# Two feed-forward stages rewritten as 64 slots each, with the quantiser's trials of the first moved to GpSimd

## What was changed

The function for both feed-forward stages is written anew. Weights come as 32 pieces of 128 x 512: six are turned before the first slot, the other 26 in the 16 slots of the first pass, at most two in each. All four passes are one row of 64 slots without loops; a slot holds an up product, a down product of two slots earlier, and at set slots the turn of a row of the next pass (slots 5, 7, 9, 11 of a pass) and the tail of a row of the pass before (slots 4, 6, 8, 10 of the next pass). The first pieces of both stages are loaded while the stage before still runs. The sum leaves PSUM through ACT and not DVE. In fs the quantiser keeps its four chunks (the cross attention keeps six), but 11 of the 16 trials of a chunk now run on POOL, five on DVE, with three error tiles in turn. The semaphores of the early pieces, here and in mha, are no longer taken from the pool of used ones.

```diff
 NKV_CHUNKS = 6
+FFN_CHUNKS = 4
+FFN_ON_DVE = (2, 5, 8, 11, 14)
...
+        qz = Quantiser(ph, ctx, t["L1_ffn_w_fc"], w_fc_q, 16 - NC, NC, on_pool=True, depth=2, on_dve=FFN_ON_DVE) if signed else None
...
+        order = [("u", 0), ("u", 1)] + [("d", 0, r) for r in range(KC)]
+        pieces_in = {}
+        for m in range(HC):
+            own = ([("d", 1 + m // 4, m % 4)] if m < 12 else []) + ([("u", m + 2)] if m < 14 else [])
+            pieces_in[m] = [len(order) + k for k in range(len(own))]
+            order += own
+        NP = len(order)
+        number = {piece: k for k, piece in enumerate(order)}
+        bank_of_first = [bank[n] for n in (2, 3, 4, 5, 6, 7, 0, 1, 6, 7)]
+
+        turns = {HC * (g - 1) + 5 + 2 * j: 4 * g + j for g in range(1, BG) for j in range(G)}
+        tails = {HC * (g + 1) + 4 + 2 * j: 4 * g + j for g in range(BG - 1) for j in range(G)}
+        tails.update({NS + 2 + j: 4 * (BG - 1) + j for j in range(G)})
+        last_tail = 4 * (BG - 1)
+        norms = {m + (2 if e < last_tail else 1): e for m, e in tails.items()}
...
+        def early():
+            for s_, n in old_raw:
+                sp.wait_ge(s_, n)
+            for m in range(PR):
+                load_piece(m)
+
+        def quant_at(m):
+
+            return m
...
         def do_pe():
-            w["turn"]()
-            w["ready"]()
-            g.start_pe()
-            pe.sem_inc(hlo.sem, 2)
-            pe.sem_inc(used.sem, ring)
-
...
+                last.then_inc(w_turned.sem, 1)
+
+            def up(m):
+                g, c = divmod(m, HC)
+                since(pe, activated, m - 2)
+                if g == 0:
+                    since(pe, w_done, number["u", c])
+                if c == 0:
+                    since(pe, x_lo, 4 * g + 3)
...
+            def down(m):
+                g, c = divmod(m, HC)
+                since(pe, h_lo, m)
+                if g == 0:
+                    since(pe, w_done, number["d", c // 4, 3])
                 for f in range(KC):
-                    key = ("y", f)
...
-            with pe.Fori(0, g.iters) as i:
-                g.turn_x(i)
-            ...
-                for c in range(HC + 2):
-                    if c < HC:
-                        up(i, c)
-                    if c >= 2:
-                        down(i, c - 2)
-                g.tail_pe(i)
...
+            for m in range(6):
+                turn_piece(m, bank_of_first[m])
+            for e in range(4):
+                if e >= 2:
+                    since(pe, w_done, 2 + e)
+                turn_x(e, bank_of_first[6 + e])
+            for m in range(NT):
+                if m < NS:
+                    up(m)
+                for k in pieces_in.get(m, []):
+                    if order[k][0] == "d":
+                        since(pe, w_done, max(n for n in range(k) if order[n][0] == "d"))
+                        since(pe, x_lo, 3)
+                        turn_piece(k, tail_bank)
+                    else:
+                        since(pe, w_done, max(n for n in range(k) if order[n][0] == "u"))
+                        since(pe, x_lo, max([3] + [e for n, e in turns.items() if n < m]))
+                        turn_piece(k, aux_bank)
+                if 2 <= m < NS + 2:
+                    down(m - 2)
+                if m in turns:
+                    e = turns[m]
+                    if e < 8:
+                        since(pe, w_done, max(n for k in range(m + 1) for n in pieces_in.get(k, [0])))
+                    since(pe, x_lo, e - 1)
+                    turn_x(e)
+                if m in tails:
+                    turn_back(tails[m])
...
+
+            def piece_hi(m, from_):
+                since(act, w_turned, m)
+                nc.scalar.activation(target(m, 0), from_[:].rearrange("p (c d) -> p c d", c=4),
+                                     ACT.Sign if signed else ACT.Copy).then_inc(w_hi.sem, 1)
...
+            for m in range(NT):
+                if m < NS:
+                    since(act, up_full, m)
+                    since(act, h_lo, m - 2)
+                    if signed:
+                        nc.scalar.activation(v[m % 2][:], h_bank[m % 2][:, 0:N], ACT.Relu,
+                                             scale=small["us"][:, m % HC:m % HC + 1]).then_inc(activated.sem, 1)
+                    else:
+                        nc.scalar.activation(v[m % 2][:], h_bank[m % 2][:, 0:N], ACT.Relu).then_inc(activated.sem, 1)
+                if m < NS:
+                    since(act, activated if signed else squared, m)
+                    g, c = divmod(m - HR, HC)
+                    if c < HC - 1:
+                        since(act, used, (HC - 1) * g + c)
+                    else:
+                        since(act, y_full, KC * g + KC - 1)
+                    copy_hi(hh[m % HR][:], v[m % 2][:]).then_inc(h_hi.sem, 1)
+                    for k in pieces_in.get(m, []):
+                        piece_hi(k, tail_bank if order[k][0] == "d" else aux_bank)
+                if quant_at(m) is not None:
+                    for i in range(NC):
+                        if 0 <= quant_at(m) - 16 * i - 3 < 16:
+                            qz.square(i, quant_at(m) - 16 * i - 3)
+                if m % HC == 1 and m > HC:
+                    g = m // HC - 1
+                    for f in range(KC):
+                        since(act, y_full, KC * g + f)
...
+                            nc.scalar.activation(yT[:, f, :], y_bank[f][:, 0:N], ACT.Copy, scale=out_scale[:, f:f + 1])\
+                                .then_inc(y_out.sem, 1)
...
+                if m in turns:
+                    turned_hi(turns[m])
...
+                if m < NS and not signed:
+                    since(dve, activated, m)
+                    nc.vector.tensor_tensor(v[m % 2][:], v[m % 2][:], v[m % 2][:], ALU.mult).then_inc(squared.sem, 1)
+                if not signed:
+                    for k in pieces_in.get(m, []):
+                        piece_lo(k, tail_bank if order[k][0] == "d" else aux_bank)
+                if m < NS:
+                    since(dve, h_hi, m)
+                    sub_lo(hl[m % HR][:], v[m % 2][:], hh[m % HR][:]).then_inc(h_lo.sem, 1)
+                if quant_at(m) is not None:
+                    for i in range(NC):
+                        k = quant_at(m) - 16 * i
+                        if k in (0, 1):
+                            qz.before(i, (k,))
+                        if 0 <= k - 2 < 16 and k - 2 in qz.on_dve:
+                            qz.dve_unit(i, k - 2)
+                        if 0 <= k - 4 < 16:
+                            qz.sum_up(i, k - 4)
+                        if 20 <= k < 24:
+                            qz.after(i, (k - 20,))
+                if m in turns:
+                if m in norms and norms[m] < last_tail:
+                    normalise(norms[m])
+                if m in tails:
+                    add_rows(tails[m])
+                if m in norms and norms[m] >= last_tail:
+                    normalise(norms[m])
...
+            for m in range(NT):
+                if quant_at(m) is not None:
+                    for i in range(NC):
+                        k = quant_at(m) - 16 * i
+                        if 0 <= k < 16 and k not in qz.on_dve:
+                            qz.pool_trial(i, k)
...
+        finish(ph, dict(early=early, sp=do_sp, pe=do_pe, act=do_act, dve=do_dve, pool=do_pool),
+               [(s_.sem, s_.upto(s_.events - 1)) for s_ in out_in] + ([qz.stored()] if signed else []))
```

More of the change, by code:

```diff
@@ L1949, in ffn @@
         ctx, G = ExitStack(), 4
+        N, BG = G * S, B // G
+        NS = HC * BG
+        NT = NS + 10
         parts = 1 if signed else 2
+        HR = 3
         wu = [sb(f"{ph}_wu{s}", [P, KC, HID], F32R, ctx) for s in "hl"[:parts]]
         wd = [sb(f"{ph}_wd{s}", [P, HC, D], F32R, ctx) for s in "hl"[:parts]]
[L1954 to L1963, removed]
         small, small_load, small_wait = small_loads(ph, ctx, [
@@ L1975, in ffn @@
[L1975 to L1984, removed]
@@ L1986, in do_sp @@
-        def do_sp():
-            if not signed:
-                w["first"]()
-            w["rest"]()
+        xt = [sb(f"{ph}_xt{n}", [P, KC, 2, N], F32R, ctx) for n in range(2)]
+        v = [sb(f"{ph}_v{n}", [P, N], F32, ctx) for n in range(2)]
+        hh, hl = ([sb(f"{ph}_h{s}{n}", [P, N], F32R, ctx) for n in range(HR)] for s in "hl")
+        yT = sb(f"{ph}_yT", [P, KC, N], F32, ctx)
+        stats, mv, var, rstd = ([sb(f"{ph}_{c}{n}", [S, k], F32, ctx) for n in range(2)]
+                                for c, k in (("stats", 6), ("mv", 2), ("var", 1), ("rstd", 1)))
@@ new lines, in ffn @@
+        quarter = lambda n: raw[n // 4][:, n % 4 * 512:(n % 4 + 1) * 512]
+        if signed:
+            raw_piece = [quarter(n) for n in range(8)]
+            x = [sb(f"{ph}_x{n}", [S, D], F32, ctx)[:] for n in range(2)]
+            res = [sb(f"{ph}_res{n}", [S, D], F32, ctx)[:] for n in range(4)]
```

(173 more changed lines are left out.)

78 lines of the change are left out of this document (45 added, 33 removed).

## What the kernel has to compute

```python
# first block: weights are signs
h = relu((x @ sign(up_weight).T) * up_scale)
x = layernorm(x + (h @ sign(down_weight).T) * down_scale * output_scale)
# second block: weights are quantised in blocks of 64, 16 scales tried for each block
base = max(amax(abs(wb)), 1e-8) / 15
for s in linspace(0.4, 1.0, 16):
    deq = clip(round(wb / (base * s)), -15, 15) * base * s
    err = sum((deq - wb) ** 2)          # the scale with the least err is kept
h = relu(x @ w_fc_q.T) ** 2
x = layernorm(x + h @ w_proj_q.T)
```

## Baseline

| | |
|---|---|
| time before, median of 3 runs | 3420.49 us (3419.67 to 3423.7) |
| profiled execution, its time and its span | 3424.33 us, 3422.6 us |
| busy in the span: PE, DVE, ACT, POOL | 84%, 64%, 49%, 42% |
| fs: first weight transpose, first product of pass 1 and of pass 2 | 1542.56, 1588.23, 1662.92 us |
| fs: last store issued, next stage's first PE work | 1886.09, 1892.19 us |
| fq: first weight load issued, first weight transpose, first product of pass 1 and of pass 2 | 3039.68, 3045.18, 3085.42, 3168.66 us |
| fq: last product, last store issued | 3405.12, 3416.04 us |
| POOL's four operations of a trial in the stage mh, mean | 639, 669, 641, 1333 ns |
| one tile's relu, high copy (ACT), low part (DVE) in fs | 577, 538, 575 ns |

### Profiler output for the unedited kernel

One profiled execution on the slowest core, in us unless ns is written; L12 is line 12 of the kernel. 1 busy time (PEld: TensorE's weight loads), 2 busy tenths in 40 slices (PEclk: granted clock), 3 DMA queues, 4 the chain that ended last, 5 costly groups with the idle time before them and its releaser, 6 DMA issues. The chain is left out here.

```text
span 3422.6 us, 50078 instructions
## 1 busy us (share of the span) xinstructions
PE 2870.3 (84%) x16144; PEld 2552.0 (75%) x16144; DVE 2186.4 (64%) x4362; ACT 1663.6 (49%) x4231; POOL 1454.3 (42%) x1793
## 2 busy tenths in 40 slices
PE   5699999658999999967777799999999846659998
PEld 4588888647888888856766688888888835548898
DVE  3468887546878887753677476777676857653333
ACT  1156666306888777624333455566565523332211
POOL 0067777304666673110000477888878920000000
PEclk9899999768999999988988899999999967779999
DMA  3544555244333333323111312212111133330110
GB/s 127 185 140 149 156 153 168 89 121 137 113 110 108 110 104 115 107 64 109 35 35 47 119 53 92 76 37 84 58 62 52 39 103 92 93 130 17 29 30 28
DMA packets 217239, 314.16 MB, mean 92 GB/s; under 512 B 47554, under 2 KB 113190, under 8 KB 214918
## 3 DMA queue, kind: packets, MB, share of 16 engines
q1 hardware_dynamic: 217030, 311.57, 29.4%
HBM read 215.15 MB, written 96.37 MB: 91 GB/s over the span
## 5 line engine op out<-in xcount | busy, mean ns | idle before, releaser
L923 POOL TENSOR_TENSOR mh_quant_d<-mh_quant_a,mh_quant_d 128x512 f32<-128x512 f32 x208 | 277.2, 1333 | 17.4
L998 ACT ACTIVATE mh_quant_d<-mh_quant_d 128x512 f32<-128x512 f32 x256 | 159.8, 624 | 120.6 <-POOL mh_quant_d L923 120.6
L901 DVE TENSOR_REDUCE mh_quant_err<-mh_quant_d 128x8 f32<-128x512 f32 x256 | 173.5, 678 | 37.6 <-ACT mh_quant_d L998 35.8
L1643 PE MATMUL bank<-ga_eT,ga_v 128*128 128x400 f32 (+1 forms) x384 | 169.8, 524 | 25.9 <-DVE ga_zl L1829 25.8
L917 POOL TENSOR_SCALAR mh_quant_d<-mh_quant_a 128x512 f32<-128x512 f32 x208 | 133.0, 639 | 133.7 <-DVE mh_quant_err L901 84.0
L1600 PE MATMUL bank<-ga_xt,ga_wqh 128*128 128x400 f32 x512 | 177.1, 408 | 1.6 <-DVE ga_xt L163 1.6
L1793 ACT ACTIVATE ga_e<-ga_e,ga_nm 100x361 f32<-100x361 f32 x256 | 152.9, 597 | 36.7 <-DVE ga_nm L1888 35.1
L1916 POOL TENSOR_TENSOR ga_qrs<-ga_qms,minus_half 100x4 f32<-100x4 f32 x64 | 68.1, 1063 | 228.6 <-DVE ga_qms L1823 228.6
L2098 DVE TENSOR_TENSOR fq_v<-fq_v 128x400 f32<-128x400 f32 x64 | 36.8, 576 | 198.7 <-ACT fq_v L2071 198.7
L1882 DVE SCALAR_TENSOR_TENSOR ga_e<-bank,ga_qrs,ga_mask 100x361 f32<-100x361 f32 x256 | 151.3, 591 | 18.6 <-PE bank L169 17.5
L1789 ACT ACTIVATE ga_e<-ga_e,ga_rs 100x361 f32<-100x361 f32 x256 | 152.8, 597 | 17.4 <-DVE ga_rs L1870 17.4
(11 more groups left out here) (432 smaller groups left out, 10557.9 us busy)
## 6 DMA issues: line engine op xcount, KB each, us to landing
keys_turned<-kv_kt SPq DMA_DIRECT2D x16, 1448.0 KB, 5.9
ga_kt<-keys_turned SPq DMA_DIRECT2D x64, 362.0 KB, 3.0
ga_xt<-x_turned SPq DMA_DIRECT2D x48, 400.0 KB, 4.9
mh_xt<-x_turned SPq DMA_DIRECT2D x48, 400.0 KB, 4.5
qkv<-m_rows SPq DMA_DIRECT2D x16, 1000.0 KB
kv_rows<-qkv SPq DMA_DIRECT2D x50, 320.0 KB, 3.4
kv_ctx<-in_ctx SPq DMA_DIRECT2D x32, 256.0 KB, 5.1
values<-kv_v SPq DMA_DIRECT2D x16, 512.0 KB, 4.2
```

The lines of the kernel that those rows point to most:

```text
L901: nc.vector.tensor_reduce(self.of(self.err, i)[:, s, :], self.error(i, s), AX, ALU.add).then_inc(self.summed.sem, 1)
L923: nc.gpsimd.tensor_tensor(e, a[:], e, ALU.subtract).then_inc(self.diff.sem, 1)
L998: nc.scalar.activation(self.error(i, s), self.error(i, s), ACT.Square).then_inc(self.squared.sem, 1)
L1643: last = nc.tensor.matmul(z_bank[:, 0:N], v[m % 3][0:kk, c, :], eT[m % 2][0:kk, c, :], start=c == 0, stop=c == 2, skip_group_check=True)
```

## Timing with the edit

Run time went down by 3.5%.

With the change the kernel takes 3299.86 us (median; 3298.37 to 3302.78), against 3420.08 us before: a ratio of 0.9649, 95% interval 0.9632 to 0.9666. That is 120 us less; 145 us were forecast.

The account below looks back on a forecast made before the run. TensorE bounds both feed-forward stages only inside their passes and otherwise waits; about 95 us less in the first and 50 us in the second, all on the path, gave 3420 - 145 = 3275 us, between 3250 and 3312 us.

Parts of the forecast that it names:

- Products can start after six pieces of weights, and the other transposes fit between the slots: Both feed-forward stages: products start after two up blocks and one row of down blocks, about 12 us after opening.
- The second stage gains about 50 us: Second feed-forward stage: start falls about 34 us, three gaps go (41 us), 25 us of transposes enter the slots.
- The first stage takes 254 us, 95 us less: First feed-forward stage: 12 us start, 186 us products, about 30 us transposes, 14 us tail, 12 us stalls.
- the term that was too small: First feed-forward stage: 12 us of stalls where the quantiser, now on POOL with DVE, is late.
- The step that failed: First feed-forward stage: POOL trials of about 3.5 us, 11 of 16, give 2.4 us per slot, under TensorE's 2.9.
- the strongest counter-case: First stage: trials, squares, sums in program order block slots to 6 us or more, about 200 us extra; slower 0.02.

## Review

### Why the prediction was right, and which of its terms was too small

**The main cause.** The gain of 120 us comes from products that start earlier in each of the two stages and from TensorE standing still less once they run; it is not from moving trials to GpSimd, which cost 26 to 30 us (by the ratios and by the medians). Before, the first product of a feed-forward stage came 46 us after its start; after, 16.8 and 13.2 us: 61 us of the 120. From there on the first stage gained 38.3 us and the second 20.9 us. TensorE had stood still for 51.6 us between the first product and the last relu of the first stage, much of it between passes (12.2 of the 20 us at the end of the first pass), and for 17.5 us between the products of the second. With the change it stood still for 19.3 us in the first and not at all in the second. The granted clock over these stretches rose from 0.89 to 0.95 and from 0.96 to 0.99 on average. With all 16 trials back on VectorE (and three rounding tiles for them instead of one) and the rest of the change kept, the kernel took 3269.9 us against 3299.9 us.

**"Products can start after six pieces of weights, and the other transposes fit between the slots": right.** With the 26 other pieces turned in one go inside the first slot, the kernel took 3333.5 us: about 34 us of the 120 come from turning them under the products. How the rest of the earlier start divides between fewer pieces ahead of it and loads that are issued while the stage before still runs was not tested. In the second stage that one go held the products up for 30.5 us. The forecast had the start falling by about 34 us in the second stage; it fell by 32.5 us.

**"The second stage gains about 50 us": right.** It gained 53.4 us. Here TensorE works without a gap from the first product to the last; in the middle of the stage it is busy for 30.00 us of 30.

**"The first stage takes 254 us, 95 us less": wrong by 28 us.** It took 282.5 us, 67 us less. The forecast added 12 us up to the first product, 228 us of products, transposes and stalls (12 us of these for a late quantiser), and 14 us behind the last product. Measured were 16.8 us, 242.0 us (to the end of the last product, 1800.8 us) and 23.7 us. Without the quantiser, which leaves four chunks unquantised, the stage took 241.6 us:

```profile
1769.05 0.34 PE L2143 MATMUL bank<-fs_hl,fs_wdh 128*128 128x400 f32 x1
...
1783.21 3.32 PE L2546 MATMUL bank<-ident,raw 128*128 128x128 f32 x16 [10.82 <-DMA x<-fs_res]
```

There 13.8 us lie from the end of the last product (1769.4 us) to the next stage's first work, where 14 us were forecast, so both the stalls and the longer end are the quantiser's, and its 12 us are the term that was too small: with POOL doing trials its price is 41 us, with VectorE doing all of them 8.4 us. That the other terms come to 242 us as forecast is in part luck: without the quantiser the start took 17.5 us instead of 12 and the products with their transposes 210.2 us instead of 216. The start is late because ScalarE's first sign waited until 1548.4 us for the small scale vectors, which are loaded behind the rows.

**The step that failed.** The prediction set POOL's work per slot, about 3.5 us a trial and 2.4 us a slot, against TensorE's 2.9 us, and took the rest as slack but for 12 us of stalls. Both sizes hold: the four operations measured 695, 664, 707 and 1399 ns on average, 3.47 us in all. What the sum left out is the order in which the engines run. POOL may start a trial only when VectorE has summed the trial three before it; ScalarE then squares the trial ahead of the next tile's relu, and VectorE needs POOL's reciprocal deviation, queued behind trials, before it goes on. A trial that is late by 3 us therefore stops two engines on which every product depends. In the passes after the first, where tails are added, ScalarE waited 66 us for trials and VectorE 24 us for the deviation, and TensorE stood still for 0.6 to 4.2 us of every 20 between 1640 and 1800 us, where it had no gap from 1580 to 1640 us.

**That most of it is the waits, and not POOL's work as such, is shown.** POOL running the operations of 44 trials, with nobody waiting for them and no squares, sums or trials on VectorE, left the kernel at 3260.7 us, against 3258.1 us without them. Nor is it one wait alone. With a fourth error tile, squares and sums one slot later, ScalarE's wait fell from 66 to 11 us and the kernel stayed at 3298.5 us, because VectorE still waited; with the deviation made on VectorE, as a reciprocal without the root, that wait went and the kernel took 3294.0 us, because ScalarE still waited. With both, and still 11 of 16 trials on POOL, it took 3280.3 us, and TensorE stood still for 5.2 us instead of 19.3 us, where each edit alone left 16.9 and 15.2 us. Each wait hid a part of the other; how large a part is uncertain, as the times of these kernels spread over 4 to 11 us. What remains to the 3269.9 us with all trials on VectorE was not taken apart; behind the last relu that kernel needs 24.5 us, the one with both edits 27.5 us.

**Where the strongest counter-case went.** The prediction named this very chain, trials, squares and sums in program order, as the way to a slower kernel, with slots of 6 us or more, 3.1 us above TensorE's own. It was there, but at a sixth of that price: from first product to last relu the stage took 238.1 us, and 205.9 us without the quantiser, so 32.2 us over 64 slots or 0.5 us a slot. In 19.3 us of these TensorE stood still; for the other 12.9 us it was busy longer with the same products. From 1622 to 1800 us its granted clock was 0.94 on average, and without the quantiser 1.00 from 1622 to 1769 us; by these numbers the lower clock is worth about 10 us (178 x 0.06), an estimate.

### What to carry to other kernels

An engine whose work per step fits under the bottleneck can still hold it up if the engines that feed the bottleneck wait for it in program order: price the latest moment at which each result is needed, not only the sum of work per step. When one late producer feeds two engines, removing one wait may show little (1.4 and 5.9 us here, 19.5 us for both); remove both before the theory is dropped. And moving work to an idle engine should be tried against leaving it: here VectorE at 97% busy (from 1640 to 1660 us, kernel 3269.9 us) was better than VectorE at 78% with a late helper (3299.9 us).

### What the runs showed of the hardware

With POOL at work some of VectorE's instructions took longer, and others did not. In the first feed-forward stage, line, engine, tile, count, busy us, mean ns and idle time, of the changed kernel:

```profile
L926 POOL TENSOR_TENSOR fs_quant_d<-fs_quant_a,fs_quant_d 128x512 f32<-128x512 f32 x44 | 61.6, 1399 | 3.7
...
L165 DVE TENSOR_TENSOR fs_hl<-fs_v,fs_hh 128x400 fp32r<-128x400 f32 x64 | 45.2, 707 | 50.0 <-ACT fs_hh L162 49.5
L904 DVE TENSOR_REDUCE fs_quant_err<-fs_quant_d 128x8 f32<-128x512 f32 x64 | 43.2, 677 | 2.8 <-ACT fs_quant_d L1001 2.6
...
L2293 DVE TENSOR_SCALAR fs_res<-fs_res,fs_mv,fs_rstd 100x512 f32<-100x512 f32 x16 | 9.8, 614 | 24.4 <-POOL fs_rstd L2348 24.4
```

The low part, which reads two tiles in SBUF, took 707 ns on average, and 576 ns without trials on POOL; the sum over a block, which reads one, took 677 ns, against 679 ns with all trials on VectorE. The Trainium skill, "GPSIMD Engine Reference", section "Key points", says that GpSimd shares its SBUF interfaces with VectorE and that it contends with VectorE's instructions that have two SBUF inputs, or run in a 2-port mode. The trace agrees for two inputs, with these numbers. But one tile as input does not protect an instruction: the normalise, which reads one tile and two values for each row, took 614 ns here, 537 ns without the quantiser and 889 ns with POOL running trials that nobody waited for. In which mode it ran no run here shows. In that last kernel the slowing cost nothing, on a VectorE with less to do.

Some of TensorE's gaps also showed in its clock. In the changed kernel the granted clock was 0.91 on average from 1640 to 1660 and from 1680 to 1700 us, with 3 to 4 us of gaps in each, a mix of the level of 2.4 GHz and the lower one of 1.2 GHz; from 1580 to 1640 us without a gap, and from 1580 to 1760 us of the kernel without the quantiser, where TensorE was busy for all of 180 us, it was 1.00. Gaps did not always lower it: with the deviation made on VectorE it stayed at 1.00 from 1640 to 1660 us, with TensorE busy for 16.74 of 20 us.
